# A four-layer graph network on one core: the last layer's edge-feature products made in layer 0, and its first activation with an edge a partition

### Which function is being tuned?

```
src, dst = (edge_index[0], edge_index[1])
edge_feat = concatenate([x[src], x[dst], edge_attr], axis=-1)   # 512 + 512 + 64
h = mish(edge_feat @ W1 + b1)
messages = mish(h @ W2 + b2)
agg = segment_sum(messages, dst, num_segments=x.shape[0])
u = mish(concatenate([x, agg], axis=-1) @ W3 + b3)
out = u @ W4 + b4
y = x + out          # then layer norms
```

### What was edited?

The products of the edge features with their part of W1 are made in layer 0's attention, from the same transposed features, and stored in `ec_dram`, an edge a row. The edge loop loads 256 such rows into one of four buffers, and both gathers add to them; `pre` is gone. The first mish works on this buffer, with an edge a partition; its result is transposed by TensorE into PSUM and split from there into high and low parts, one of the high parts on ScalarE. `edge_mlp_nodes` and `edge_mlp` are one stage; the gathers of the first table wait only for its store. The product of x with the upper half of W3 moves from `edge_mlp_out` to this stage, and its result stays in `xT` and is added with b3. `eaT` for all edges is no longer kept.

```diff
+        for k in range(ET // Q):
+            sp.wait_ge(sem["ecout"], 2 * (k + 1))
+            sp.dma_start(ec_dram[:, Q * k:Q * (k + 1)], ec[:, k % 2]).then_inc(st["s_ec"][k % 2], 16)
...
+        def products_out(k):
+            if k >= 2:
+                act.wait_ge(st["s_ec"][k % 2], 16 * (k // 2))
+            for u in range(2):
+                act.wait_ge(sem["ecmm"], 2 * k + u + 1)
+                act.activation(ec[:, k % 2, 2 * u:2 * u + 2, :], ps[:, 2 * u:2 * u + 2, :], ACT.Copy
+                               ).then_inc(sem["ecout"], 1)
...
+        def feature_products(k):
+
+            pe.wait_ge(sem["eaT"], k + 1)
+            if k == 0:
+                pe.wait_ge(sem["cnt"], NT)
+                pe.wait_ge(sem["wcl"], 1)
+            for u in range(Q):
+                if k >= 1 and u % 2 == 0:
+                    pe.wait_ge(sem["ecout"], 2 * (k - 1) + u // 2 + 1)
+                edges = eaT[:, k % 2, u * P:(u + 1) * P]
+                m = product(pe, ps[:, u, :], [(edges, Wch[:]), (edges, Wcl[:])])
+                if u % 2 == 1:
+                    m.then_inc(sem["ecmm"], 1)
...
+        pe.wait_ge(sem["ecout"], ET // 2)
...
+    W3x = cx.wA[:, 2]
+    W2f = cx.wB[:, 0:CT * C].rearrange("p (k n) -> p k n", k=CT)
+    x2 = cx.wB[:, 2048:4096].rearrange("p (r u c) -> p r u c", r=2, u=B)
+    g = cx.wB[:, 4096:8192].rearrange("p (r u c) -> p r u c", r=G, u=B)
+    f = cx.wA[:, 3].rearrange("p k c -> p (k c)").rearrange("p (a u c) -> p a u c", a=2, u=B)
...
+    split = Split(cx, "s8x", m_hl[:],
+                  [step for k in range(2) for step in
+                   chunks([(cx.xT[:, c, :], W[:, k * CT + c, :]) for c in range(CT)], 4 * (1 - k))]
+                  + chunks([(W3x[:, c, :], cx.xT[:, c, :]) for c in range(CT)], 4))
+    ec_dram = st["ec_dram"].rearrange("(p t) c -> p t c", p=P)
...
+    SPAN = {"mish1": (-2, NB - 3), "second": (-1, NB - 2), "mish2": (0, NB - 1), "sum": (1, NB)}
...
+        sp.dma_start(W2f, rows(io["L3_gnn_W2"])).then_inc(st["s_w7"], 16)
+        sp.dma_start(W3x, rows(io["L3_gnn_W3"][0:C, :])).then_inc(st["s_w3x"], 16)
+        for b in range(G):
+            sp.dma_start(g[:, b], ec_dram[:, B * b:B * (b + 1)]).then_inc(s_e[b], 16)
+        for k, (dram, done) in enumerate((("xa_dram", "xa"), ("xb_dram", "xb"))):
             sp.wait_ge(sem["out"], NT * (k + 1))
-            sp.dma_start(dram.rearrange("(n p) c -> p n c", p=P), out[:, k]).then_inc(sem["dram"], 16)
-        sp.wait_ge(sem["dram"], 32)
+            sp.dma_start(st[dram].rearrange("(n p) c -> p n c", p=P), tables[:, k]).then_inc(sem[done], 16)
+        sp.wait_ge(sem["mm"], 2 * NT)
+        sp.dma_start(W[:, 0:CT, :], rows(io["L3_gnn_W3"][C:2 * C, :])).then_inc(st["s_w8"], 16)
+        sp.dma_start(W[:, CT:2 * CT, :], rows(io["L3_gnn_W4"])).then_inc(st["s_w8"], 16)
+        for b in range(G, NB):
+            sp.wait_ge(sem["h"], b - G + 1)
+            sp.dma_start(g[:, b % G], ec_dram[:, B * b:B * (b + 1)]).then_inc(s_e[b % G], 16)
+
+    @block.gpsimd
+    def _(pool):
+        pool.wait_ge(sem["xa"], 16)
+        for k in range(NB + 1):
+            if k < NB:
+                pool.wait_ge(s_e[k % G], 16 * (k // G + 1))
+                for u in range(B):
+                    pool.indirect_dma_start(g[:, k % G, u, :], None, st["xa_dram"],
+                                            Offset(ap=cx.src_i[:, B * k + u:B * k + u + 1], axis=0), compute_op=ALU.add
+                                            ).then_inc(s_a[k % G], 16)
+            if k >= 1:
+                b = k - 1
+                if b == 0:
+                    pool.wait_ge(sem["xb"], 16)
+                pool.wait_ge(s_a[b % G], 16 * B * (b // G + 1))
+                for u in range(B):
+                    pool.indirect_dma_start(g[:, b % G, u, :], None, st["xb_dram"],
+                                            Offset(ap=cx.dst_i[:, B * b + u:B * b + u + 1], axis=0), compute_op=ALU.add
+                                            ).then_inc(s_b[b % G], 16)
...
+        split.vector(dve, CT + 2, 2 * CT + 2)
+        for n in range(NT):
+            dve.wait_ge(sem["mm"], NT + n + 1)
+            dve.tensor_copy(tables[:, 1, n, :], ps[:, n, :]).then_inc(sem["out"], 1)
+        split.vector(dve, 2 * CT + 2, 3 * CT)
+        dve.wait_ge(sem["wh"], 1)
+        dve.tensor_tensor(W2l[:], W2f, W2h[:].bitcast(F32), ALU.subtract).then_inc(sem["wl"], 1)
+        for c in range(CT):
+            dve.wait_ge(sem["mm"], 2 * NT + c + 1)
+            dve.tensor_copy(cx.xT[:, c, :], ps[:, 4 + c, :]).then_inc(sem["xw"], 1)
+        dve.sem_inc(sem["sum"], 2)
+
+        def body(k, r, at, on):
+
+            def second_out(u):
+                dve.wait_ge(sem["w2"], at(B, B + u + 1))
+                if k >= 1 and u == 0:
+                    dve.wait_ge(sem["m"], at(1, 0))
+                dve.tensor_tensor(x2[:, 1 - r, u, :], ps[:, 2 + u, :], b2[:], ALU.add).then_inc(sem["x2"], 1)
+
+            if "second" in on:
+                second_out(0)
+            if "mish1" in on:
+                dve.wait_ge(sem["t1"], at(1, 3))
+                if k >= -1:
+                    dve.wait_ge(sem["tr"], at(B, 2 * B))
+                dve.tensor_tensor(f[:, 0], g[:, (k + 2) % G], q1[:], ALU.mult).then_inc(sem["h"], 1)
+            if "mish2" in on:
+                dve.wait_ge(sem["sum"], at(1, 1))
+                for u in range(B):
+                    dve.tensor_scalar(oh[:, r, u, :], cx.iota_h[:], cx.dst_f[:, bass.ds(at(B, u), 1)],
+                                      None, ALU.is_equal).then_inc(sem["oh"], 1)
+            if "second" in on:
+                second_out(1)
+            if "mish1" in on:
+                if k >= 0:
+                    dve.wait_ge(sem["w2"], at(B, B))
+                dve.wait_ge(sem["tr"], at(B, 2 * B + 1))
+                dve.tensor_copy(hh[:, r, 0].rearrange("p c e -> p (c e)"), ps[:, 0, :]).then_inc(sem["hh0"], 1)
+                for u in range(B):
+                    dve.wait_ge(sem[f"hh{u}"], at(1, 3))
+                    dve.tensor_tensor(hl[:, r, u].rearrange("p c e -> p (c e)"), ps[:, u, :],
+                                      hh[:, r, u].rearrange("p c e -> p (c e)").bitcast(F32), ALU.subtract
+                                      ).then_inc(sem[f"hl{u}"], 1)
+            if "mish2" in on:
+                dve.wait_ge(sem["t2"], at(1, 1))
+                if k >= 1:
+                    dve.wait_ge(sem["ml"], at(1, 0))
+                dve.tensor_tensor(f[:, 1], x2[:, r], q2[:, r], ALU.mult).then_inc(sem["m"], 1)
+                dve.wait_ge(sem["m"], at(1, 1))
+                dve.tensor_copy(mh[:, r], f[:, 1]).then_inc(sem["mh"], 1)
+                dve.wait_ge(sem["mh"], at(1, 1))
+                dve.tensor_tensor(ml[:, r], f[:, 1], mh[:, r].bitcast(F32), ALU.subtract).then_inc(sem["ml"], 1)
+
+        rounds(dve, body)
...
+            own = (k + 2) % G
+            if "mish2" in on:
+                act.wait_ge(sem["x2"], at(B, B))
+                if k >= 2:
+                    act.wait_ge(sem["m"], at(1, -1))
+                act.activation(q2[:, r], x2[:, r], ACT.Sigmoid, scale=-1.0).then_inc(sem["q2"], 1)
+            if "second" in on:
+                act.wait_ge(sem["tr"], at(B, 2 * B))
+                if k >= 1:
+                    act.wait_ge(sem["w2"], at(B, 0))
+                act.activation(hh[:, 1 - r, 1].rearrange("p c e -> p (c e)"), ps[:, 1, :], ACT.Copy
+                               ).then_inc(sem["hh1"], 1)
+            if "mish1" in on:
+                act.wait_ge(s_b[own], at(B * 16 // G, 48 - 8 * own))
+                if k >= -1:
+                    act.wait_ge(sem["h"], at(1, 2))
+                act.activation(q1[:], g[:, own], ACT.Sigmoid, scale=-1.0).then_inc(sem["q1"], 1)
+                act.wait_ge(sem["q1"], at(1, 3))
+                act.activation(q1[:], q1[:], ACT.Arctan).then_inc(sem["a1"], 1)
+            if "mish2" in on:
+                act.wait_ge(sem["q2"], at(1, 1))
+                act.activation(q2[:, r], q2[:, r], ACT.Arctan).then_inc(sem["a2"], 1)
+            if "mish1" in on:
+                act.wait_ge(sem["a1"], at(1, 3))
+                act.activation(q1[:], q1[:], ACT.Sin, bias=cx.half_pi[:], scale=-2.0).then_inc(sem["t1"], 1)
+            if "mish2" in on:
+                act.wait_ge(sem["a2"], at(1, 1))
+                act.activation(q2[:, r], q2[:, r], ACT.Sin, bias=cx.half_pi[:], scale=-2.0).then_inc(sem["t2"], 1)
+
+        rounds(act, body)
...
+        split.tensor(pe, 2 * CT, 3 * CT, lambda n: pe.wait_ge(sem["out"], n + 1), sem["mm"])
+        pe.wait_ge(sem["out"], 2 * NT)
 
         def body(k, r, at, on):
             if "second" in on:
                 if k == -1:
                     pe.wait_ge(sem["wl"], 1)
-                pe.wait_ge(sem["hl"], at(1, 2))
                 for u in range(B):
+                    pe.wait_ge(sem[f"hl{u}"], at(1, 2))
                     if k >= 0:
```

(161 more changed lines are left out.)

189 lines of the change are left out of this document (13 added, 176 removed).

### Where does the old version spend its time?

How to read it: one execution, slowest core, us unless ns; L and a number is a source line. 1 busy time by engine, 2 the same in 40 slices (tenths; PEclk the granted TensorE clock), 3 DMA queues, 4 the chain that set the end, 5 groups by cost and what they waited for, 6 DMA issues and landing times. The chain is left out here.

```text
span 1192.2 us, 13349 instructions
## 1 busy us (share of the span) xinstructions
PE 967.2 (81%) x4457; PEld 755.9 (63%) x4460; DVE 794.1 (67%) x1500; ACT 590.3 (50%) x761; POOL 393.0 (33%) x360
## 2 busy tenths in 40 slices
PE   3976673899679679897886965589999999999863
PEld 2742352555557558686765754578888888888652
DVE  6555883565465597369655454378888888888566
ACT  2462431111135356345532522477787788878451
POOL 5775787777000000000000002554454445441100
PEclk8987987799889789998987978699999999999987
DMA  6164003666400420100043013754454554441100
GB/s 211 39 260 182 4 3 101 189 193 190 107 1 1 167 80 1 36 1 1 1 150 97 1 53 100 212 106 97 94 99 94 96 98 96 98 88 35 27 1 35
DMA packets 49581, 102.69 MB, mean 86 GB/s; under 512 B 16384, under 2 KB 16384, under 8 KB 48896
## 3 DMA queue, kind: packets, MB, share of 16 engines
q0 software_dynamic: 24224, 52.54, 20.1%
q1 hardware_dynamic: 22672, 44.33, 10.7%
q10 hardware_dynamic: 2640, 5.24, 1.3%
HBM read 88.82 MB, written 13.27 MB: 86 GB/s over the span
## 5 line engine op out<-in xcount | busy, mean ns | idle before, releaser
L1586 POOL DMA_INDIRECT g<-xa_dram,src_i x64 | 70.5, 1102 | 553.1 <-POOLq L68 438.6
L185 PE MATMUL ps<-parts 128*128 128x512 f32 x792 | 197.6, 411 | 40.4 <-DVE parts L172 39.3
L185 PEld LDWEIGHTS ps<-parts 128*128 128x128 f32 x792 | 156.8, 200 | 80.6 <-DVE parts L172 27.3
L1592 POOL DMA_INDIRECT g<-xb_dram,dst_i x64 | 100.7, 1573 | 55.3 <-DMA g<-xa_dram,src_i 45.9
L142 PE MATMUL ps<-W2h,hh 128*128 128x512 f32 x256 | 101.3, 396 | 4.8 <-DVE hl L1633 4.8
L142 PE MATMUL ps<-W2h,hl 128*128 128x512 f32 x256 | 101.0, 394 | 0.0
L142 PE MATMUL ps<-W2l,hh 128*128 128x512 f32 x256 | 100.9, 394 | 0.0
L1720 PE MATMUL ps<-oh,mh 128*128 128x512 f32 x256 | 99.8, 390 | 1.1 <-DVE ml L1652 1.1
L1720 PE MATMUL ps<-oh,ml 128*128 128x512 f32 x256 | 99.6, 389 | 0.0
L498 POOL DMA_INDIRECT s<-s_dram,pair_i x70 | 75.2, 1075 | 31.5 <-issue 21.0
L725 PE MATMUL ps<-xT,local_f 128*128 128x512 f32 x140 | 79.1, 656 | 4.6 <-DVE xT L593 4.2
(11 more groups left out here) (340 smaller groups left out, 2207.1 us busy)
## 6 DMA issues: line engine op xcount, KB each, us to landing
s_dram<-wB SPq DMA_DIRECT2D x4, 2048.0 KB, 7.6
wB<-in_L_gnn_W_dram SPq DMA_DIRECT2D x4, 2048.0 KB, 11.5
wA<-in_L_gnn_W_dram SPq DMA_DIRECT2D x3, 2048.0 KB, 9.6
wB<-in_L_gnn_W_dram SPq DMA_DIRECT2D x1, 4096.0 KB, 15.0
wB<-in_edge_attr_dram SPq DMA_DIRECT2D x1, 2048.0 KB, 7.6
wA<-in_L_gnn_Wfc_dram SPq DMA_DIRECT2D x1, 2048.0 KB, 20.7
s<-s_dram,pair_i POOLq DMA_INDIRECT x70, 2.4
wA<-v_dram,dst_s POOLq DMA_INDIRECT x70, 3.7
```

The source lines that it names most:

```text
L185: m = pe.matmul(self.ps[:, bank + n, :], a[:, i % 2, 0, cols], b[:, i % 2, 1, :], start=first and j == 0, stop=last and j == 2)
L1586: pool.indirect_dma_start(g[:, b % 2, u, :], None, st["xa_dram"], Offset(ap=cx.src_i[:, tile:tile + 1], axis=0)).then_inc(s_a[(b % 2) * B ...
L1592: pool.indirect_dma_start(g[:, b % 2, u, :], None, st["xb_dram"], Offset(ap=cx.dst_i[:, tile:tile + 1], axis=0), compute_op=ALU.add).then_ ...
```

### How fast was the old version?

| | |
|---|---|
| Time, median of 3 runs | 1196.78 us (1194.82 to 1197.63) |
| Profiled execution | 1194.15 us, span 1192.2 us |
| TensorE busy | 967.2 us (81%) |
| VectorE busy | 794.1 us (67%) |
| ScalarE busy | 590.3 us (50%) |
| GpSimd busy | 393.0 us (33%) |

### What was expected?

The prediction took TensorE to set the pace of the edge loop, where the change acts mostly; 24 + 10 + 12 - 3 = 43 us saved gave 1154 us, with a range of 1143 to 1174 us.

### What happened to the run time?

The edit saved 1.5% of the run time.

| | before | after |
|---|---|---|
| Time, median | 1195.80 us (1193.84 to 1197.63) | 1177.43 us (1175.58 to 1181.40) |
| Ratio, with its 95% interval | | 0.9851 (0.9820 to 0.9882) |
| Span of the profiled execution | 1192.2 us | 1175.6 us |

What follows compares the result with a forecast made beforehand.

Steps and rivals of the forecast that it cites:

- 24 us from shorter rounds of the edge loop: Edge loop: TensorE, still ending last, saves 0.75 us in each of 32 rounds, 24 us.
- 10 us from an earlier start of it: Before the loop: one barrier falls and first gathers start at the first table's store; second product 10 us earlier, an estimate.
- 12 us from the last stage: Last stage: it loses four split steps of about 2.75 us and the aggregate's copies, 12 us.
- 3 us in layer 0's attention: Layer 0's attention: 128 products and 32 copies added; the last block delays the last guard sums, costing 3 us.
- TensorE set the pace of the loop after the change too: Edge loop: TensorE needs about 10.2 us a round, against 10.97 us before, and still ends last.
- ScalarE at 9.5 us: Edge loop: ScalarE gains one 0.6 us copy, 9.5 us a round, without its wait for the evicted first-layer input.
- eight transposes at 1.1 us: Edge loop, TensorE: eight transposes remain, at most their weight load of 143 ns each, 1.1 us a round.
- The feared case: Edge loop: transfers do not keep up, rounds take 12.4 us, 46 us more, kernel 1224 us; chance of slower 0.04.
- most of it hides: Layer 0's attention: most added products and copies hide where TensorE is busy 7.85 of 20 us; 3 us remain.

### Why the prediction missed by 23 us

The prediction had 1154 us as the sum of four terms: 24 us from shorter rounds of the edge loop, 10 us from an earlier start of it, 12 us from the last stage, less 3 us in layer 0's attention. The kernel took 1177.4 us. The direction was right, and in the last stage the size; three terms were not. By the profiles the loop gave 15.4 us and not 24, its start 1.6 us and not 10, and the attention cost 11.3 us and not 3: each missed by some 8 us. In the loop two errors partly cancel: waiting table loads cost about 14 us, the largest single cause, and TensorE needed less than was assumed.

- **The main cause: a ScalarE table load behind a wait.** The prediction let TensorE set the pace of the loop after the change too, at 10.2 us a round against 10.97, with ScalarE at 9.5 us and no wait of its own in the way. That was the step that failed. Without the products of the edge features in the loop ScalarE no longer waits for the first layer, and its next wait is for the second-layer eviction, on which the next rounds' chain hangs: sigmoid, the second copy of the high part, sigmoid, two arctangents, table load, sine, VectorE's product, TensorE's transposes. ScalarE waits there for two semaphores, that of the eviction and that of the second mish's product on VectorE, and before this sigmoid it has to load another function table. In two of the four unrolled rounds the wait for the eviction stood ahead of the table load and not behind it, so that 1.28 us of load came onto the chain; these rounds take 11.2 us, the others 9.8 us. With the wait for the product removed, which the other one implies since VectorE makes that product ahead of the eviction, all rounds took 9.97 us, TensorE was busy for 280.00 of 280 us, and the kernel took 1162.0 us, 15.4 us less (the edge stage 389.1 us in place of 403.4). With the two waits swapped three of four loads stood behind the wait, and the kernel took 1191.3 us, 13.9 us more. In the kernel before the eviction was over at 1088.33 us when the table load began at 1089.57 us, in a steady round, so that a wait ahead of the load cost nothing there.
- **TensorE's own need was estimated too high, not too low.** The prediction had eight transposes at 1.1 us and a round at 10.2 us. In the kernel without the wait for the product the transposes take 0.79 us (998.03 to 998.82 us), and a round 9.97 us. With this alone the loop would have given more than the 24 us: the edge stages from the first product with W2 on take 331.1 us there, 30 us less than before.
- **The transfers did not reverse the gain.** The feared case was that two adding gathers and a third load would not keep up, at 80% of the DMA engines by estimate. The share was 0.78 as estimated. With the load of the feature products left out and the first gather not adding it was 0.49, and the rounds stayed at 11.1 and 9.8 us.
- **The attention cost 11.3 us, not 3.** The prediction saw TensorE busy for 7.85 of 20 us and let all but the last block hide; the step that failed is that most of it hides. TensorE was busy for 17.72 of the same 20 us afterwards, and the lateness began before the last block: against the kernel without any products, the exponentials of the last group but one already started 9.0 us later. Without products ScalarE had waited 6.16 and 10.68 us for VectorE before the last two groups' exponentials; with them it came to both later than VectorE. What the prediction also left out is the order on ScalarE and the buffers: the last two blocks' copies waited 1.84 and 3.31 us for a store of an earlier block to free one of two buffers, while the gathers of the values had started and the DMA share was 0.98 (206 to 222 us); the last exponentials, which the stage's end depends on, stood behind them and started at 218.7 us. With the exponentials put ahead of the last copies they started at 211.1 us and the next stage 5.7 us earlier. Without any products the stage ended 10.4 us earlier. The remaining 5 us or so belong to the products too; whether TensorE, ScalarE's copies or their alternation sets them stays open. Such a stage end varied by 3.3 us between executions that don't differ up to there, so the 11.3 us are known to about 2 us.
- **The start of the loop came 1.6 us earlier, not 10.** The 10 us were an estimate without a row behind it. The barrier did go, and the first gather started 26.3 us after the stage's start where it had been 34.6. But GpSimd then stood for 6.53 us until the second table had landed. The copy of that table out of PSUM now stands behind two split steps of the added third product on VectorE, started 3.9 us later in its stage and ended 3.6 us later (its store is issued 32.3 us after the stage's start, where it was 28.75). The store and the first adding gathers share the DMA engines with 2 MB of weights: with these loaded later the first product with W2 started 2.9 us earlier, and with no feature loads and a plain first gather, but the weights where they were, it started as early (54.7 us after the stage's start against 54.6). The rest, some 2 us, stays open.
- **The last stage gave 14.1 us where 12 had been forecast**, since four split steps and the copies of the aggregate were gone as predicted. And 3.3 us were lost in stages that the change doesn't touch. They took 394.5 to 397.4 us in the seven profiles of kernels with the change or a variant of it, 396.9 us with the feature products left out, and 393.8 us in the one profile of the kernel before. So the products are not to blame; whether something else in the change costs a microsecond or so there stays open.

The Trainium skill, page "ScalarE: Activation LUTs", section "What ACT_TABLE_LOAD costs", gives 1283 ns for a table load, the mean of every group of loads here, and about 2.66 us in all for a switch with a drain. By the latter figure a round with a waiting load would be longer by more than the 1.2 us that were seen (11.2 against 9.97 us). Here the load starts 0.02 us after the sine and the sigmoid 0.02 us after the load, so the measured 1.28 us is what counts. The rule of the Trainium skill, page "ScalarE: Activation LUTs", section "Table sets: the hidden batching unit", to batch activation calls by set is kept by this loop (two loads a round); what was lost here lay in where the load stood.

### What carries over to other kernels?

When a change takes away the wait that used to absorb everything on an engine, follow the chain through that engine instruction by instruction, table loads included: a busy sum of 9.5 us in a round of 10 says nothing on what stands behind which wait. Put only the one wait that really comes last directly before an activation that needs a new table (with two there, either of them came out ahead of the load in both orders tried), drop waits that are implied by others, and look in the profile whether the load starts before or after the releaser. And where a stream of copies is held back by its stores, put the work that the stage's end waits for ahead of it in the engine's program.

### What did the runs show that was not expected?

- The same source line gave two orders of instructions in one unrolled loop, and so rounds of 11.2 and 9.8 us in pairs; the mean of 10.5 us in a group hides it, the idle time ahead of the table loads (26.0 us in 27) shows it.
- A store of 1 MB landed in 4.2 us at the median, and in 8.8 us at the worst, with the value gathers beside it.
- An adding gather of the first table takes 1757 ns of issue on average in the loop, against 1078 ns for the plain one before, and this did not set the loop's pace: with the adding gathers in place and the wait for the second mish's product removed, TensorE was busy for 280.00 of 280 us, and GpSimd for 174.72.
